# Two stacked recurrences: the second layer eight slots behind instead of seven, its preparation moved into the first slots

### What does this kernel compute?

```python
# x: 128 sequences x 128 steps x 512; cond: 128 x 512
def step0(h, z_t):                      # layer 0, Wh = W[:, :512], Wz = W[:, 512:]
    gate = sigmoid(h @ Wh.T + z_t @ Wz.T + b)
    h_new = tanh(h * (1 - alpha) + gate * z_t)
    return h_new, h_new
x = x + scan(step0, cond, x over time)

xw = x @ Wx + b                         # layer 1
def step1(h, xw_t):
    h_new = tanh(xw_t + h @ Wh)
    return h_new, h_new
x = x + scan(step1, cond, xw over time)
```

### What was edited?

The second layer runs 8 slots behind the first. Layer 0's input products stand in slots 0 and 1 of every four, layer 1's in slots 2 and 3; layer 0's pieces of input are split in even slots, layer 1's in odd ones, one slot later than before. The weights' bounds, which were the largest magnitude by VectorE, are now the sum of squares by ScalarE (`Square` with `accum_out`), summed and then made into scales as before, with the exponent halved. Layer 1's bounds, scales and split weights, and the first state's copy for layer 1, which stood before the slots, now stand in slots 0 to 5, the weights in four pieces per matrix instead of two. Layer 1's rows of bias are split on GpSimd in slots 1 to 3. VectorE rounds the first chunk of inputs instead of ScalarE, and a second group of warming matmuls is added.

```diff
-LAG = 7
+LAG = 8
-SLOTS0, SLOTS1 = (0, 3), (1, 2)
+SLOTS0, SLOTS1 = (0, 1), (2, 3)
-W_PARTS = 2
+W_PARTS, W_PIECES = 2, 4
+SUM1, TURN1, SPREAD1, TAKE1 = 0, 0, 1, 2
...
         def piece_of(at):
-            if at % 2:
+            if at % 2 == 0:
                 chunk = at // CHUNK[0] + 2
                 return (0, chunk * CHUNK[0] // PIECE + at % CHUNK[0] // PIECE) if chunk < N0 else None
-            return (1, at // 2 - 1) if 2 <= at <= T else None
+            return (1, (at - 3) // 2) if 3 <= at <= T + 1 else None
...
 # TensorE, ahead of the slots
-            turn_peaks(0)
+            turn_squares(0)
             spread_early(0)
+            keep_warm(WARM)
             turn_x_peak()
+            keep_warm(WARM)
             spread_set(0)
-            keep_warm(WARM)
...
-            turn_peaks(1)
-            spread_early(1)
-            spread_set(1)
 # TensorE, at the end of a slot
+                if at == TURN1:
+                    turn_squares(1)
+                if at == SPREAD1:
+                    spread_early(1)
+                    spread_set(1)
...
 # ScalarE
+            def sum_squares(layer, which, n, src, count):
...
+                nc.scalar.activation(squares[:, :size].rearrange("p (k n) -> p k n", k=src.shape[1]), src, ACT.Square,
+                                     accum_out=square_parts[layer][:, which, n:n + 1]).then_inc(square_part_made[layer], 1)
...
 # ScalarE, after the first layer's part of a slot
+                if at == SUM1:
+                    sum_weight_squares(1, W_REC, 1)
+                if at == TAKE1:
+                    act.wait_ge(early_made[1], 1)
+                    load_scales(1)
+                if TAKE1 <= at < TAKE1 + W_PIECES:
+                    for n in range(2):
+                        which, piece = divmod(2 * (at - TAKE1) + n, W_PIECES)
+                        round_w(1, which, piece, scales[1][:, C_REC:C_REC + 1] if which else early[1][:, W_IN:W_IN + 1],
+                                W_PIECES)
...
 # VectorE, ahead of the slots (what goes)
-            first_state(1)
-            cut_first(1)
-            for which in (W_IN, W_REC):
-                for n in range(W_PARTS):
-                    find_peak_part(1, which, n)
-            find_early(1)
-            find_scales(1)
...
-            for n in range(W_PARTS):
-                cut_w(1, W_IN, n, early[1][:, W_IN:W_IN + 1])
-            for n in range(W_PARTS):
-                cut_w(1, W_REC, n, scales[1][:, C_REC:C_REC + 1])
 # VectorE, after cut_h(0, t) of a slot
+                if at == 0:
+                    cut_first(1)
+                    first_state(1)
+                if at == TURN1:
+                    sum_parts_of_squares(1)
+                if at == SPREAD1:
+                    find_early(1)
+                    find_scales(1)
+                if at == TAKE1:
+                    take_early(1)
+                    take_scales(1)
+                    dve.wait_ge(scales_made[1], 1)
+                    fill_scale_row(1)
+                if TAKE1 <= at < TAKE1 + W_PIECES:
+                    for n in range(2):
+                        which, n = divmod(2 * (at - TAKE1) + n, W_PIECES)
+                        cut_w(1, which, n, scales[1][:, C_REC:C_REC + 1] if which else early[1][:, W_IN:W_IN + 1], W_PIECES)
...
 # GpSimd
-            split_bias(0)
-            split_bias(1)
+            pool.wait_ge(early_made[0], 1)
+            for n in range(len(BIAS_ROWS)):
+                split_bias(0, n)
...
+                    if 1 <= t <= len(BIAS_ROWS):
+                        split_bias(1, t - 1)
```

More of the change, by code:

```diff
@@ L20 @@
 CHUNK = (8, 4)
-LAG = 7
+LAG = 8
 PIECE = 2
-SLOTS0, SLOTS1 = (0, 3), (1, 2)
+SLOTS0, SLOTS1 = (0, 1), (2, 3)
 MANTISSA, BIAS = 23, 127
+ROOT = 64
 TOP, MOST = 14, 30
+EARLY = 2.0 * BIAS + TOP - ROOT
 STATE = 2.0 ** TOP
-W_PARTS = 2
+W_PARTS, W_PIECES = 2, 4
+SUM1, TURN1, SPREAD1, TAKE1 = 0, 0, 1, 2
 W_IN, W_REC, COND = range(3)
@@ L42, in cond_recurrences @@
     N0, N1 = T // CHUNK[0], T // CHUNK[1]
-    assert T % CHUNK[0] == 0 and x.shape[0] == P and K == 4 and LAG % 4 == 3
+    assert T % CHUNK[0] == 0 and x.shape[0] == P and K == 4 and LAG % 4 == 0
     HALVES = (range(K // 2), range(K // 2, K))
@@ L86, in cond_recurrences @@
         ones_wide = sb("ones_wide", [P, P])
-        peak_parts = per_layer(sb, "peak_parts", [P, 3, W_PARTS])
-        peak = per_layer(sb, "peak", [P, 3])
+        squares = sb("squares", [P, K * K * P // W_PARTS], BF16)
+        square_parts = per_layer(sb, "square_parts", [P, 3, W_PARTS])
+        square_sum = per_layer(sb, "square_sum", [P, 3])
         top = per_layer(sb, "top", [1, 3])
@@ L128, in cond_recurrences @@
                  for par in range(2)] for half in range(2)]
-        acc1 = [bank(f"acc1_{par}")[:, :].rearrange("p (n g t b) -> p n g t b", n=2, g=K, b=B) for par in range(2)]
+        acc1_bank = [bank(f"acc1_{par}") for par in range(2)]
+        acc1 = [a[:, :].rearrange("p (n g t b) -> p n g t b", n=2, g=K, b=B) for a in acc1_bank]
         gate_bank = [bank(f"gate{half}") for half in range(2)]
         gate = [a[:, :2 * K // 2 * B].rearrange("p (k b two) -> p k b two", k=K // 2, two=2) for a in gate_bank]
-        peak_row = gate_bank[0][0:1, P:4 * P].rearrange("p (n q) -> p n q", n=3)
-        spread = gate_bank[0][:, P - 4:P]
+        spare = [gate_bank[0], acc1_bank[1]]
+        top_row = [a[0:1, P:4 * P].rearrange("p (n q) -> p n q", n=3) for a in spare]
+        early_spread, spread = [a[:, P - 3:P] for a in spare], [a[:, P - 7:P - 3] for a in spare]
         warm_out = gate_bank[1][:, :]
@@ L142, in cond_recurrences @@
         b_step, scale_row_made = per_layer(sem, "b_step"), per_layer(sem, "scale_row_made")
-        peak_part_made, peak_made, peak_turned, early_step, early_sent, early_made = (
-            per_layer(sem, n) for n in ("peak_part_made", "peak_made", "peak_turned", "early_step", "early_sent", "early_made"))
+        square_part_made, square_made, squares_turned, early_step, early_sent, early_made = (
+            per_layer(sem, n) for n in ("square_part_made", "square_made", "squares_turned", "early_step", "early_sent",
+                                        "early_made"))
         offset_made, set_step, set_sent, scales_made = (
@@ L158, in cond_recurrences, with w_part @@
         x1_made, out_made, stored = sem("x1_made"), sem("out_made"), sem("stored")
-        def w_part(a, n):
-            return a[:, n * K // W_PARTS:(n + 1) * K // W_PARTS]
+        def w_part(a, n, parts=W_PARTS):
+            return a[:, n * K // parts:(n + 1) * K // parts]
         def slots():
@@ L222, in keep_warm, with turn_squares @@
                 mm.then_inc(warmed, 1)
-            def turn_peaks(layer):
+            def turn_squares(layer):
                 count = 2 if layer else 3
-                pe.wait_ge(peak_made[layer], 1)
+                pe.wait_ge(square_made[layer], 1)
                 for n in range(count):
-                    mm = nc.tensor.transpose(peak_row[:, n], peak[layer][:, n:n + 1], ident[:, :])
-                mm.then_inc(peak_turned[layer], 1)
+                    mm = nc.tensor.transpose(top_row[layer][:, n], square_sum[layer][:, n:n + 1], ident[:, :])
+                mm.then_inc(squares_turned[layer], 1)
             def spread_early(layer):
                 pe.wait_ge(early_step[layer], 5)
-                nc.tensor.matmul(spread[:, :3], ones_row[:, :], early_bits[layer][:, :].bitcast(F32),
+                nc.tensor.matmul(early_spread[layer], ones_row[:, :], early_bits[layer][:, :].bitcast(F32),
                                  start=True, stop=True).then_inc(early_sent[layer], 1)
@@ L237, in turn_x_peak @@
                 pe.wait_ge(x_peak_made, 1)
-                nc.tensor.transpose(peak_row[:, 0], x_peak[:, :], ident[:, :]).then_inc(x_turned, 1)
+                nc.tensor.transpose(top_row[0][:, 0], x_peak[:, :], ident[:, :]).then_inc(x_turned, 1)
             def spread_set(layer):
                 pe.wait_ge(set_step[layer], 4)
-                nc.tensor.matmul(spread, ones_row[:, :], set_bits[layer][:, :].bitcast(F32),
+                nc.tensor.matmul(spread[layer], ones_row[:, :], set_bits[layer][:, :].bitcast(F32),
                                  start=True, stop=True).then_inc(set_sent[layer], 1)
@@ L344, in _ @@
                     if u == 0:
-                        pe.wait_ge(w_lo_made[1][W_REC], W_PARTS)
+                        pe.wait_ge(w_lo_made[1][W_REC], W_PIECES)
                     pe.wait_ge(hi_made[1], nth_state(1, u - 1))
@@ L352, in _, with round_w, sum_weight_squares @@
                 input_products(lots[1])
+                if at == TURN1:
[3 more added lines that the diff above has]
+                    spread_set(1)
         @block.scalar
         def _(act):
-            def round_w(layer, which, n, scale):
-                nc.scalar.activation(w_part(w_hi[layer][which], n), w_part(w_raw[layer][which], n), ACT.Copy,
```

(154 more changed lines are left out.)

6 lines of the change are left out of this document (3 added, 3 removed).

### Where does the old version spend its time?

The page is one execution under the profiler, slowest core; times in us unless marked ns, Lnnn a source line. Parts: engine busy times, 40 slices in busy tenths (PEclk is TensorE's granted clock), DMA queues, the critical chain, the costliest instruction groups (busy, mean ns, idle before and its releaser), DMA issues.

```text
span 400.4 us, 23064 instructions; the slowest of 8 cores (398.1 to 400.4 us)
## 1 busy us (share of the span) xinstructions
PE 326.3 (81%) x9942; PEld 305.7 (76%) x9942; DVE 274.6 (69%) x1235; ACT 224.4 (56%) x1153; POOL 127.2 (32%) x348
## 2 busy tenths in 40 slices
PE   0104437999999999999999999999999999999874
PEld 0001225899999899998999999989999999899863
DVE  3596885677777777776777777777777777666632
ACT  1012154566666666666666666666666666566631
POOL 2490002233333333333333333333333333332311
PEclk9999855799999999999999999999999999998886
DMA  7990000000000000000000000000000000000000
GB/s 203 299 316 25 0 2 2 4 5 29 6 30 3 32 5 31 4 29 6 24 12 18 16 14 22 8 27 4 31 5 31 4 30 5 30 4 31 4 29 26
DMA packets 5297, 14.09 MB, mean 35 GB/s; under 512 B 838, under 2 KB 1094, under 8 KB 5196
## 3 DMA queue, kind: packets, MB, share of 16 engines
q1 hardware_dynamic: 4896, 12.59, 9.7%
q10 hardware_dynamic: 300, 0.05, 0.1%
HBM read 8.44 MB, written 4.19 MB: 32 GB/s over the span
## 4 chain that ended last, share of the span: by engine, by line
PE 36%; DVE 22%; ACT 16%; POOL 12%; issue 9%; DMA 3%; ACTq 0%; SPq 0%; POOLq 0%; DVEq 0%
PE acc L276 15%; PE acc L286 13%; POOL x L715 7%; ACT h L418 6%; POOL x_leaked L683 5%; DVE arg L582 5%; ACT x_parts L370 5%; DVE z L569 4%; PE acc L259 4%; DVE h_parts L590 3%; ACT gate L412 3%; DMA w_rec<-wh 3%; ACT h_parts L423 2%; DVE x_peak_parts L493 2%; PE acc L261 2%
## 5 line engine op out<-in xcount | busy, mean ns | idle before, releaser
L276 PE MATMUL acc<-h_parts,w_lo_rec 128*128 128x16 f16 x4096 | 159.7, 170 | 23.0 <-ACT h_parts L423 17.2
L276 PEld LDWEIGHTS acc<-h_parts,w_lo_rec 128*128 128x128 f16 x4096 | 131.3, 96 | 36.1 <-ACT h_parts L423 29.1
L286 PE MATMUL acc<-h_parts,w_hi_rec 128*128 128x32 f16 x4096 | 155.7, 177 | 0.7 <-DVE h_parts L590 0.5
L569 DVE TENSOR_REDUCE z<-acc 128x32 f32<-128x64 f32 (+1 forms) x381 | 94.0, 247 | 59.5 <-PE acc L286 36.3
L286 PEld LDWEIGHTS acc<-h_parts,w_hi_rec 128*128 128x128 f16 x4096 | 132.8, 96 | 1.8 <-DVE h_parts L590 0.9
L259 PE MATMUL acc<-x_parts,w_hi_in 128*128 128x128 f16 (+1 forms) x768 | 120.4, 243 | 0.0
L683 POOL TENSOR_TENSOR x_leaked<-h,leak 128x64 f32<-128x64 f32 x127 | 42.3, 333 | 243.4 <-DVE h_parts L590 243.4
L261 PE MATMUL acc<-x_parts,w_lo_in 128*128 128x64 f16 (+1 forms) x768 | 110.6, 206 | 0.0
L590 DVE SCALAR_TENSOR_TENSOR h_parts<-h,h_parts 128x32 f16<-128x32 f32 (+1 forms) x381 | 70.3, 210 | 19.9 <-ACT h_parts L423 15.8
L582 DVE TENSOR_TENSOR_SCAN arg<-gate,x_leaked 128x64 f32<-128x64 f32 x256 | 59.7, 273 | 25.4 <-ACT gate L412 25.1
L259 PEld LDWEIGHTS acc<-x_parts,w_hi_in 128*128 128x128 f16 x768 | 72.2, 100 | 2.5 <-issue 0.3
(11 more groups left out here) (77 smaller groups left out, 161.5 us busy)
## 6 DMA issues: line engine op xcount, KB each, us to landing
out<-outs SPq DMA_DIRECT2D x15, 256.0 KB, 2.4
x_in<-x SPq DMA_DIRECT2D x7, 512.0 KB, 14.8
w_rec<-wh SPq DMA_DIRECT2D x4, 512.0 KB, 14.9
w_in<-wz SPq DMA_DIRECT2D x2, 512.0 KB, 5.8
w_in<-wx SPq DMA_DIRECT2D x2, 512.0 KB, 18.5
x_in<-x SPq DMA_DIRECT2D x2, 256.0 KB, 16.5
out<-outs SPq DMA_DIRECT2D x1, 192.0 KB, 1.9
b_rows<-b ACTq DMA_DIRECT2D x6, 2.0 KB
```

Of the source, the lines that this page charges most:

```text
L276: mm = nc.tensor.matmul(acc[:, 0, at, :], w_lo[layer][W_REC][:, k, g * P:(g + 1) * P], h_parts[layer][:, k, 0, :], start=first and step == ...
L286: mm = nc.tensor.matmul(acc[:, :, at, :], w_hi[layer][W_REC][:, k, g * P:(g + 1) * P], h_parts[layer][:, k, :, :], start=False, stop=k == ...
L569: nc.vector.tensor_reduce(z[layer][:, of(ks), :], acc(chunk), AXIS.X, ALU.add).then_inc(z_made[layer], 1)
```

### How long did it take before?

| what | before |
|---|---|
| time, median of 3 runs (lowest to highest) | 403.3 us (403.12 to 403.88) |
| profiled execution: its own time, span of its slowest core | 402.47 us, 400.4 us |
| busy of the span: TensorE, VectorE, ScalarE, GpSimd | 81%, 69%, 56%, 32% |
| chain that ended last: TensorE, VectorE, ScalarE, GpSimd | 36%, 22%, 16%, 12% |

### What was predicted before the run?

It took a serial prelude, then steady slots with TensorE dense except one gap per pair, from ScalarE waiting for GpSimd's sum. 403.3 - 20 - 12 + 10 = 381.3, with lag zero to one; predicted 381 us, range 373 to 391.

### Faster or slower?

The edit saved 2.8% of the run time.

The changed kernel takes 392.4 us (median; 391.66 to 393.37), against 403.59 us of the kernel before timed beside it: ratio 0.9724, 95% interval 0.9699 to 0.975, so about 11 us faster. The profiled execution took 391.66 us, its slowest core's span is 389.9 us against 400.4.

What follows compares the result with a forecast made beforehand.

Steps and rivals of the forecast that it cites:

- 20 us won in the slots with both layers: Steady part: ScalarE's wait for GpSimd's sum should vanish; some 60 pairs would give 24 us, counted as 20.
- 12 us less prelude: Serial prelude before the first layer's first step: first sums read near 46 instead of 57.83 us, about 12 us saved.
- 10 us of it coming back in the first slots: Slots 0 to 5: moved bounds' tail, scales, broadcasts and cutting cost 10 us, from 2 x 2.39 us cutting, as much rounding and scales.
- at most 1 us for the longer lag: End of the kernel: one slot more costs about 2 us, less one paired slot; called zero to one us.
- ScalarE's wait for GpSimd's sum: Steady slots: ScalarE waits 0.48 us per pair before rounding layer 2's piece, delaying TensorE's weight load 0.41 us; should vanish.
- the wait of 20.4 us in 50 pairs: Steady part, over 250 us: TensorE's waiting on late weight loads; if all went, some 60 pairs would give 24 us.
- the first layer's own chain: Steady slots: the first layer's chain nearly fills a slot, so the gain is counted as 20 us instead of 24.
- The forecast's rival: Same-size wait replaces the lag's, as gates waiting for VectorE, and first slots stall 16 us, not 10: about 408 us; slower 0.04.

### Why the prediction had the direction right and the size wrong

The forecast was 381 us, from 20 us won in the slots with both layers, 12 us less prelude, 10 us of it coming back in the first slots, and at most 1 us for the longer lag. The kernel took 392.4 us.

- **That the gain comes from ScalarE's wait for GpSimd's sum: right.** In the kernel before, ScalarE had to wait for that sum before rounding layer 1's piece of input, in every second slot, 25.3 us over 250 us, and TensorE with it. With the lag, the places of the input products and the later pieces alone the kernel took 392.11 us, the whole gain; with the lag and the places but the pieces where they had been it took 403.77 us, no gain, and ScalarE waited 25.6 us again. This is the main cause of the measured 11 us: the piece is rounded one slot later, in the odd slots, some 2 us after its sum is ready (206.71 against 204.78 us in the changed kernel's timeline), so nothing waits.

- **That 60 pairs of slots give 20 us: this step failed.** The 118 slots from slot 9 to slot 127 went from 299.34 to 287.50 us, 11.8 us less. I had scaled the wait of 20.4 us in 50 pairs to 60 and cut it a little for the first layer's own chain, and let nothing take the place of the wait in the sum; so I left out what the lag does to GpSimd. With a lag of 7, an odd number, its input sum stood in odd slots and its output sum in even ones; with 8 both stand in odd slots, one right behind the other, and the second runs from 204.74 to 205.19 us while VectorE makes layer 1's low part, which then takes 0.50 us instead of 0.21. With the output sum moved behind the scan, nothing else touched, that part took 0.215 us on average instead of 0.362, the 118 slots 278.25 us, and the kernel 382.72 us. So the 20 us were there to be had (299.34 - 278.25 = 21.1), and this contention took 9.25 of them. The forecast's rival, another wait in place of the old one, was thus real, at less than half of its size.

- **That the prelude shrinks by 12 us: too low; that 10 us come back: too low by more.** The first sums of slot 0 came at 41.58 us instead of 57.75, 16.2 us earlier. But from there to slot 9 the changed kernel took 38.94 us, and 22.23 us with the lag, the places and the later pieces alone, so the moved preparation costs 16.7 us there. The forecast's rival had named 16 us for this. Layer 0 runs alone in slots 0 to 7, each step behind the last, and the preparation delays it. By the starts of VectorE's sums, the first two slots took 5.95 and 6.21 us instead of 3.38 and 2.30: in the trace, the recurrent products stand behind input products that wait for VectorE's cut of the second chunk, then behind the broadcasts of layer 1's scales, which wait for VectorE's small steps. I priced the cutting from its rows, but neither this order nor the contention with GpSimd: two cuts of 512 columns took 2.54 us beside the split of the bias rows and 1.58 us without it, and with that split put back ahead of the slots the kernel took 389.28 us. The rest of the stall was read from the trace, and no run takes it apart. The clock is not the reason: with 0.50 of full speed granted to TensorE in both, slots 2 to 5 of the changed kernel took 18.90 us, slots 1 to 4 of the kernel before 10.05. On balance the moved preparation is worth nothing: with it the kernel reaches slot 9 at 80.52 us, without it at 80.28.

- **That the slot of lag costs at most 1 us: right.** With the lag, the places and the later pieces alone, the stretch from the sums of slot 127 to the end is 2.6 us longer than before (22.02 against 19.46 us; 21.88 in the changed kernel), and the stretch from slot 0 to slot 9 is 1.6 us shorter (22.23 against 23.85), since one slot fewer there has both layers: 0.9 us together.

Against the sum of the forecast the four terms were off by -4.2 (prelude), +6.7 (what comes back), +8.2 (slots with both layers) and +0.9 us (lag), 11.6 us together; the kernel missed the forecast by 11.

The Trainium skill, "SBUF — State Buffer", section "Who interferes with whom", says that a VectorE instruction with two inputs in SBUF contends with a GpSimd instruction that reads SBUF, and that the order of issue decides which of the two is blocked. The trace agrees: VectorE's low part, with two inputs in SBUF, starts 0.03 us after GpSimd's output sum and ends 0.08 us after the sum's end. These 0.08 us are less than the 0.21 us that the low part takes alone, so part of its own time passed beside the sum. The same section says that a VectorE instruction with at most one input in SBUF, outside the two-port modes, does not contend with GpSimd; here too the trace agrees, for VectorE's two sums from PSUM that start at 204.33 us together with GpSimd's input sum take 0.52 us, and those of slot 127, from 368.02 us on, take 0.54 while GpSimd is idle (until 369.47 us):

```profile
369.47 0.46 POOL L760 TENSOR_TENSOR x<-x_in,h 128x128 f32<-128x128 f32 x1 [1.81 <-ACT h L449]
```

### What carries over to other kernels?

A wait that stands in every period of a pipeline can be removed by giving its producer a period more, and here the longer lag cost 0.9 us once; but before counting the gap as won, list what the other engines do at each point of the new period, above all where two operations move into the same slot. Before work is taken out of a serial prelude, ask whether the stretch that receives it has room behind which the work can hide; here that stretch was itself one serial chain, and the work cost as much again (16.7 us, against 16.5 saved, both compared with the long prelude at the same lag). GpSimd's place in time is worth choosing even when GpSimd is idle two thirds of the time.

### What did the runs show of the hardware that was not expected?

An operation on an engine that is 33% busy and holds 1% of the chain cost 9 us by its place in time alone: GpSimd's sum of 0.45 us stretches a two-input VectorE instruction from 0.21 to 0.50 us when that one starts just behind it. In the kernel before the same two met as well, but the low part started 0.24 us into the sum and took 0.29 us, again ending 0.08 us after it:

```profile
203.42 0.45 POOL L723 TENSOR_TENSOR outs<-x,h 128x128 f32<-128x128 f32 x1
...
203.66 0.29 DVE L590 SCALAR_TENSOR_TENSOR h_parts<-h,h_parts 128x64 f16<-128x64 f32 x1
```

TensorE's input products of the first chunk took 35.27 to 40.97 us in the changed kernel and 40.24 to 43.6 us before. The engines' busy time in these stretches (stretch, us, then busy us of PE, PEld, DVE, ACT and POOL, granted clock, DMA share, GB/s), in the changed kernel:

```profile
35.00:41.00 6.00, 5.74 (x44) 4.70 (x45) 3.48 (x11) 4.42 (x7) 0.53 (x2) 0.50 0.00 0
```

and in the kernel before:

```profile
40.20:43.60 3.40, 3.38 (x37) 2.84 (x35) 3.06 (x5) 1.04 (x2) 0.00 (x0) 1.00 0.00 0
```

The granted clock was 0.50 (1.2 GHz) in the one and 1.00 (2.4 GHz) in the other. Before, eight warming matmuls ran until the products began; in the changed kernel the second group of them ended at 32.94 us, and TensorE then stood almost idle until 35.27:

```profile
35.27 0.26 PE L267 MATMUL acc<-scale_row,b_stat 128*128 128x128 bf16 x1 [1.81 <-DVE scale_row L596]
```

That this order is the reason was not tried. If it is, it took some 2 us from what the shorter prelude could have given, an estimate from the two durations (5.70 and 3.36 us).
